# Late clip in the closing loop, state decay and gate earlier in short slots, B and C products behind the output product

### Which function is being tuned?

```python
# mamba: 128 heads of 64, 8 groups with state size 128, chunks of 128 tokens
proj = hidden @ in_proj_w.T                 # gate | x, B, C | dt
hBC = silu(causal_conv4(x, B, C) + conv_b)
dt = softplus(dt + dt_bias); A = -exp(A_log)
Y_diag = ((C B^T) * exp(segment_sum(A dt))) @ (x dt)     # in a chunk
states = carried over chunks with exp(sum of A dt)
Y_off = (C @ states) * exp(cumsum(A dt))
y = rms_norm(Y_diag + Y_off + D x) * norm_w * silu(gate)
attn = y @ out_proj_w.T
# feed-forward on the normed result, xf = x / 128
inter_q = trunc(clip(silu(xf @ w_gate.T) * (xf @ w_up.T) * 128, -128, 127))
down = inter_q @ w_down.T
out = trunc(clip(down * 128, -128, 127))
x = x + layernorm(out)
```

### What does the change do?

Four places are edited. On GpSimd, in the slots of chunks 1 to 6 that have no unit, the state decay goes from the end of the slot to the place behind the mask, ahead of the sum of squares and `unit_low`. On VectorE, in slots without a unit, `gate_silu` comes before `z_low` instead of after it. On TensorE, the two products of B and C leave `to_tokens` and go behind `project_out`. In the closing loop ScalarE takes magnitude and sign straight from the product in PSUM, the clip to -128..127 is one operation behind the truncation, GpSimd makes a shift and ScalarE applies the norm.

```diff
@@ -453,6 +453,12 @@
 
                 pool.sem_inc(sem["waited"], 1)
 
+            def decay_state(hs, c, tb):
+                pool.wait_ge(sem["yoff"], 7 * hs + c)
+                pool.wait_ge(sem["s_new"], 7 * hs + c)
+                pool.tensor_tensor(heads(state[:, :]), heads(state[:, :]), per_head(tb[:, 3, c, :]),
+                                   ALU.mult).then_inc(sem["s_dec"], 1)
+
             def out_scale(hs):
                 pool.wait_ge(sem["raw_in"], 16 * (2 * hs + 2))
                 carry_wait()
@@ -551,6 +557,9 @@
                         if c < NCH - 1 or more:
 
                             mask(n + 1, (c + 1) % 2, 8 * g + (8 * half + c + 1) // 2 + 1)
+                        unit = c in UNIT_SLOTS and UNIT_SLOTS.index(c) < units(half, last)
+                        if 0 < c < NCH - 1 and not unit:
+                            decay_state(hs, c, tb)
                         if not start and n <= SLOTS - NCH:
                             square_sum(n - 1, (c - 1) % NCH, n <= NCH)
                         s = split_in(c, half, last)
@@ -566,12 +575,8 @@
                             out_low(hs)
                         if 2 <= c < 2 + XT and more:
                             gate_low(hs + 1, c - 2)
-                        if 0 < c < NCH - 1:
-                            k = 7 * hs + c
-                            pool.wait_ge(sem["yoff"], k)
-                            pool.wait_ge(sem["s_new"], k)
-                            pool.tensor_tensor(heads(state[:, :]), heads(state[:, :]), per_head(tb[:, 3, c, :]),
-                                               ALU.mult).then_inc(sem["s_dec"], 1)
+                        if 0 < c < NCH - 1 and unit:
+                            decay_state(hs, c, tb)
                         if last and half == 1 and c >= 2:
                             first_scale(c - 2)
                             if c >= 3:
@@ -999,7 +1004,7 @@
                         hs = 2 * g + half
                         start = first and half == 0 and c == 0
                         unit = UNIT_SLOTS.index(c) if c in UNIT_SLOTS and UNIT_SLOTS.index(c) < units(half, last) else None
-                        if not start:
+                        if not start and unit is not None:
                             z_low(n - 1)
                         if unit is not None:
                             no = unit_no(g, half, unit)
@@ -1013,6 +1018,8 @@
                             gate_silu(3)
                         if n + XT < PARTS:
                             gate_silu(n + XT)
+                        if not start and unit is None:
+                            z_low(n - 1)
                         if unit is not None:
                             taps(conv_no(no), w, dst, (3,))
                         if c > 0:
@@ -1108,16 +1115,18 @@
                 product(bank[:, tokens], [((unit_wh[no % 2][:, k, :], unit_wl[no % 2][:, k, :]),
                                            (xt_h[:, k, tokens], xt_l[:, k, tokens])) for k in range(KT)])
 
-            def to_tokens(n, c, par, g):
+            def to_tokens(c, par):
                 sl = slice(c * CHUNK, (c + 1) * CHUNK)
                 for i in range(XT):
                     mm = pe.transpose(p_tr[:, i * 128:(i + 1) * 128], xch[par][:, i, sl], ident[:, :])
                 mm.then_inc(sem["xtr"], 1)
-                if par == 0:
-                    if n > 0:
-                        pe.wait_ge(sem["gate_silu"], n + XT)
-                    pe.matmul(p_bg[:, 0:128], b_ch[:, sl], c_ch[g % 2][:, sl], start=True, stop=True)
-                    pe.transpose(p_bg[:, 128:256], b_ch[:, sl], ident[:, :]).then_inc(sem["bg"], 1)
+
+            def group_products(n, c, g):
+                sl = slice(c * CHUNK, (c + 1) * CHUNK)
+                if n > 0:
+                    pe.wait_ge(sem["gate_silu"], n + XT)
+                pe.matmul(p_bg[:, 0:128], b_ch[:, sl], c_ch[g % 2][:, sl], start=True, stop=True)
+                pe.transpose(p_bg[:, 128:256], b_ch[:, sl], ident[:, :]).then_inc(sem["bg"], 1)
 
             def square_total(k):
                 pe.wait_ge(sem["ssq"], SLOTS - NCH)
@@ -1239,7 +1248,8 @@
                                 gate_part(1)
                                 pe.wait_ge(sem["unit_done"], PRE - 1 - POOL_UNITS)
                                 pe.wait_ge(sem["p_done"], POOL_UNITS)
-                                to_tokens(0, 0, 0, 0)
+                                to_tokens(0, 0)
+                                group_products(0, 0, 0)
                                 gate_part(2)
                                 gate_part(3)
                         elif c > 0:
@@ -1272,7 +1282,7 @@
                             if c == NCH - 1:
                                 pe.wait_ge(sem["unit_done"], conv_no(unit_no(g, half, units(half, last))))
                             pe.wait_ge(sem["xtok"], n + 1)
-                            to_tokens(n + 1, (c + 1) % NCH, (half + (c + 1) // NCH) % 2, g + (half + (c + 1) // NCH) // 2)
+                            to_tokens((c + 1) % NCH, (half + (c + 1) // NCH) % 2)
                         if last and half == 1 and c >= 1:
                             square_total(c - 1)
                         if not start:
@@ -1281,6 +1291,8 @@
                             if not (first and half == 0 and c == 1):
                                 pe.wait_ge(sem["acc"], n - 1)
                             project_out(n - 1)
+                        if (half + (c + 1) // NCH) % 2 == 0 and n + 1 < SLOTS:
+                            group_products(n + 1, (c + 1) % NCH, g + (half + (c + 1) // NCH) // 2)
                         if last and half == 1 and c >= 3:
                             input_transpose(c - 3)
             groups(pe, group)
@@ -1377,6 +1389,9 @@
             for c in range(NCH):
                 pool.wait_ge(sem["f_veps2"], c + 1)
                 pool.tensor_tensor(rstd[:, c:c + 1], veps[:, c:c + 1], mhalf[:, c:c + 1], ALU.pow).then_inc(sem["f_rstd2"], 1)
+                pool.wait_ge(sem["f_rstd2"], c + 1)
+                pool.tensor_scalar(shift[:, 0, c:c + 1], mv[:, c, 0:1], rstd[:, c:c + 1], -1.0, ALU.mult, ALU.mult
+                                   ).then_inc(sem["f_shift2"], 1)
                 pool.wait_ge(sem["f_ln"], c + 1)
                 pool.tensor_tensor(acc[:, c, :], acc[:, c, :], x1[:, c, :], ALU.add).then_inc(sem["f_out"], 1)
 
@@ -1409,11 +1424,25 @@
                 act.activation(sign[:, :], v[:, :], ACT.Sign).then_inc(sem["f_sign"], 1)
             down_high(0, 0, 0)
             tiles(act, tile)
+
+            def out_norm(c):
+                act.wait_ge(sem["f_shift2"], c + 1)
+                act.activation(acc[:, c, :], acc[:, c, :], ACT.Identity, bias=shift[:, 0, c:c + 1], scale=rstd[:, c:c + 1]
+                               ).then_inc(sem["f_ln"], 1)
+
+            act.wait_ge(sem["f_q"], FT)
             for c in range(NCH):
-                act.wait_ge(sem["f_dv"], c + 1)
                 s = slice(512 * (c % 2), 512 * (c % 2) + 512)
-                act.activation(mag[:, s], v[:, s], ACT.Abs).then_inc(sem["f_dabs"], 1)
-                act.activation(sign[:, s], v[:, s], ACT.Sign).then_inc(sem["f_dsign"], 1)
+                act.wait_ge(sem["f_down"], c + 1)
+                if c >= 2:
+                    act.wait_ge(sem["f_dover"], c - 1)
+                act.activation(mag[:, s], psum[:, (c + 4) % 8, :], ACT.Abs, scale=128.0).then_inc(sem["f_dabs"], 1)
+                if c >= 2:
+                    act.wait_ge(sem["f_dq"], c - 1)
+                act.activation(sign[:, s], psum[:, (c + 4) % 8, :], ACT.Sign).then_inc(sem["f_dsign"], 1)
+                if c:
+                    out_norm(c - 1)
+            out_norm(NCH - 1)
 
         @block.vector
         def _(dve):
@@ -1443,41 +1472,17 @@
             tiles(dve, tile)
             dve.wait_ge(sem["f_q"], FT)
 
-            def clip_top(c):
+            for c in range(NCH):
                 s = slice(512 * (c % 2), 512 * (c % 2) + 512)
-                dve.wait_ge(sem["f_down"], c + 1)
-                if c >= 2:
-                    dve.wait_ge(sem["f_dsign"], c - 1)
-                    dve.wait_ge(sem["f_dq"], c - 1)
-                dve.tensor_scalar(v[:, s], psum[:, (c + 4) % 8, :], 128.0, 127.0, ALU.mult, ALU.min).then_inc(sem["f_v"], 1)
-
-            def clip_bottom(c):
-                s = slice(512 * (c % 2), 512 * (c % 2) + 512)
-                dve.wait_ge(sem["f_v"], FT + c + 1)
-                dve.tensor_scalar(v[:, s], v[:, s], -128.0, None, ALU.max).then_inc(sem["f_dv"], 1)
-
-            def norm_int8(c):
-                dve.wait_ge(sem["f_rstd2"], c + 1)
-                dve.tensor_scalar(acc[:, c, :], acc[:, c, :], mv[:, c, 0:1], rstd[:, c:c + 1], ALU.subtract, ALU.mult
-                                  ).then_inc(sem["f_ln"], 1)
-
-            clip_top(0)
-            clip_bottom(0)
-            for c in range(NCH):
```

(15 more changed lines are left out.)

### What did one profiled run look like?

How to read it: one execution, slowest core, us unless ns; L and a number is a source line. 1 busy time by engine, 2 the same in 40 slices (tenths; PEclk the granted TensorE clock), 3 DMA queues, 4 the chain that set the end, 5 groups by cost and what they waited for, 6 DMA issues and landing times. The chain is left out here.

```text
span 1853.6 us, 28577 instructions
## 1 busy us (share of the span) xinstructions
PE 1790.4 (97%) x9796; PEld 1415.6 (76%) x9796; DVE 1489.7 (80%) x2088; ACT 987.1 (53%) x2103; POOL 1253.8 (68%) x1195
## 2 busy tenths in 40 slices
PE   6999999999999999999999999999999999988996
PEld 5777777777777777777777777777777777776884
DVE  6688787887887887888788888887888878785778
ACT  5565555565555555555556565555555555543431
POOL 3766768677676767676768677676777776753433
PEclk9999999999999999999999999999999999999998
DMA  3432233232323232332323332323223323412211
GB/s 110 145 100 95 91 103 98 94 100 82 113 78 106 89 111 94 97 98 94 106 90 96 108 101 63 112 97 106 86 97 112 97 89 102 127 41 74 68 35 46
DMA packets 115167, 173.67 MB, mean 94 GB/s; under 512 B 13008, under 2 KB 76880, under 8 KB 110928
## 3 DMA queue, kind: packets, MB, share of 16 engines
q1 hardware_dynamic: 115024, 171.85, 29.4%
HBM read 166.44 MB, written 5.24 MB: 93 GB/s over the span
## 5 line engine op out<-in xcount | busy, mean ns | idle before, releaser
L635 ACT ACTIVATE abc<-abc,tabs 128x128 f32<-128x128 f32 x1024 | 312.7, 388 | 35.0 <-POOL abc L494 35.0
L819 DVE SCALAR_TENSOR_TENSOR xch<-psum,cw,xch 128x1023 f32<-128x1023 f32 x186 | 238.0, 1280 | 84.2 <-ACT xch L602 81.9
L1078 PE MATMUL psum<-xt_h,unit_wh 128*128 128x512 f32 (+1 forms) x664 | 260.8, 393 | 2.5 <-DVE xt_l L303 1.4
L1078 PE MATMUL psum<-xt_h,unit_wl 128*128 128x512 f32 (+1 forms) x664 | 258.5, 389 | 0.0
L1078 PE MATMUL psum<-xt_l,unit_wh 128*128 128x512 f32 (+1 forms) x664 | 258.3, 389 | 0.0
L494 POOL TENSOR_SCALAR_AFFINE_SELECT abc<-abc 128x1024 f32<-128x1024 f32 x128 | 173.2, 1353 | 108.6 <-DMA abc<-acs_scratch 108.5
L548 POOL TENSOR_TENSOR xdt<-xtok,tabs 128x512 f32<-128x512 f32 x128 | 194.1, 1516 | 59.4 <-ACT xtok L640 59.3
L846 DVE TENSOR_TENSOR abc<-abc,gb 128x1024 f32<-128x1024 f32 x128 | 214.8, 1678 | 23.4 <-ACT gb L643 21.0
L544 POOL TENSOR_TENSOR xdec<-xtok,tabs 128x512 f32<-128x512 f32 x112 | 138.0, 1232 | 119.3 <-ACT xtok L640 119.1
L1078 PE MATMUL psum<-out_wh,zt_h 128*128 128x512 f32 x512 | 213.9, 418 | 3.3 <-DVE zt_l L862 3.2
L1078 PE MATMUL psum<-xt_h,gate_wh 128*128 128x512 f32 x512 | 206.6, 403 | 0.0
(11 more groups left out here) (180 smaller groups left out, 4157.4 us busy)
## 6 DMA issues: line engine op xcount, KB each, us to landing
abc<-acs_scratch SPq DMA_DIRECT2D x128, 512.0 KB, 4.5
row_decay<-decay_scratch SPq DMA_DIRECT2D x224, 128.0 KB, 3.2
unit_raw<-w_unit SPq DMA_DIRECT2D x79, 256.0 KB, 2.8
raw<-w_out SPq DMA_DIRECT2D x16, 1026.0 KB, 7.6
raw<-w_gate SPq DMA_DIRECT2D x16, 1024.0 KB, 4.8
f_raw<-w_unit SPq DMA_DIRECT2D x20, 256.0 KB, 2.7
down_raw<-w_down SPq DMA_DIRECT2D x11, 256.0 KB, 3.0
acc<-x SPq DMA_DIRECT2D x2, 1024.0 KB, 6.6
```

The lines of the kernel that those rows point to most:

```text
L635: last = act.activation(abc[c % 2][:, h, :], abc[c % 2][:, h, :], ACT.Exp, bias=tabs[half][:, 0, c, h:h + 1])
L819: dve.scalar_tensor_tensor(dst[:, j:TOK], prod[:, 0:TOK - j], w[:, 3 - j:4 - j], dst[:, j:TOK], ALU.mult, ALU.add).then_inc(sem["tap"], 1)
L1078: mm = pe.matmul(dst, a, b, start=(first and i == 0), stop=(last and i == n - 1))
```

### What were the times without the change?

| | |
|---|---|
| median of three runs | 1855.31 us |
| profiled execution, its own time | 1855.33 us |
| its span | 1853.6 us |
| granted TensorE clock, mean | 0.991 |
| TensorE (PE) busy | 1790.4 us, 97% |
| VectorE (DVE) busy | 1489.7 us, 80% |
| GpSimd (POOL) busy | 1253.8 us, 68% |
| ScalarE (ACT) busy | 987.1 us, 53% |

### What did the forecast say?

TensorE, busy for 97% of the span, was taken to bound the main loop. The sum was 1855.3 + 20 (late weights) - 7 (close) = 1868 us, put at 1867 as part may hide, with a range of 1848 to 1877.

### Faster or slower?

The kernel now needs 1.6% more time.

The changed kernel took 1886.06 us (median of four runs, 1882.06 to 1886.43) against 1856.21 us for the kernel before in the same rounds: 1.0157 times, 95% interval 1.014 to 1.0175. It is slower by about 30 us. The forecast was 1867 us with a range up to 1877, so the time lies outside the range, and the loss is 2.5 times the one forecast.

A forecast was written before the change was run, and what follows sets the result against it.

The forecast's parts named there:

- The early state decay makes the next unit's weights late: Short slots of chunks 2 and 5: the 1.04 us decay delays the next unit, 2.9 us a group, 20 us in all.
- a margin of 0.1 us: Odd half-steps, chunks 2 and 5: GpSimd ends the weights' low half at 1018.96, the unit's first matmul starts about 1019.05.
- The gate ahead of the low part of z costs 0.3 us in chunk 7: Main loop, chunk 7: the gate moved ahead of the low part of z may cost 0.3 us.
- The products of B and C behind the output product save about as much as the gate costs: Main loop: moving the product of B and C back saves about as much as the gate's 0.3 us.
- The close gains 7 us: Closing loop: magnitude and sign read from the product gain about 7 us, with a tail about 1 us longer.
- The sum of VectorE's pieces: Closing loop over chunks: VectorE's work comes to about 4.4 us, against a round trip of 5.42 us before.
- Nothing comes back from the 3 us that VectorE gains by the earlier decay: Short slots: VectorE is freed by some 3 us but then idles before the next taps, so no gain.

### Why was the prediction half right?

The main cause of the 30 us is that two operations were put in front of work whose results TensorE takes just in time. This happens in the short slots, chunks 2, 5 and 7, which hold no convolution unit. With both put back, and all the rest of the change kept, the kernel took 1846.6 us instead of 1886.1, so these two reorderings cost 39.5 us. With only the decay early it took 1867.5 us, with only the gate early 1871.4 us. Times by slot below are means of six groups of B and C (a group is two half-steps of eight slots), against the kernel before unless said otherwise.

- **The early state decay makes the next unit's weights late, some 20 us.** Right, in mechanism and size. The prediction read a margin of 0.1 us between GpSimd's subtraction and the unit's first matmul, against a decay of 1.04 us. It put the loss in chunks 2 and 5 at 2.9 us a group; with only the decay early it was 2.85. In odd half-steps it was 0.98 to 0.99 us a slot, where 0.9 to 1.0 was forecast; in even ones 0.21 and 0.67, where 0.15 and 0.8 was. The 20 us were added up a little low, as 7.5 groups of 2.9 us are 21.8. By the whole time the decay alone cost 20.8 us (1867.5 less 1846.6).
- **The gate ahead of the low part of z costs 0.3 us in chunk 7, and nothing is counted in chunk 2.** This is the step that failed. Without the early decay the gate order cost 24.8 us (1871.4 less 1846.6), and 18.6 us with it. Against the kernel with both put back it cost 0.6 to 0.8 us in each of chunks 2 and 7, 2.8 us a group, and nothing in chunk 5. In chunk 7 of even half-steps the gate must wait for ScalarE's tanh, 0.57 us, and then takes 0.6 us more, while z had been ready to go. With the whole change the output product (that of the chunk before, with the output weights) started at 2.45 us into that slot instead of 1.44. In chunk 2 of an odd half-step the gate order moves the output product by 0.7 us. It is 1.0 us with the early decay too, as the subtraction for z then runs beside the decay and takes 1.39 us instead of 1.08. The prediction gave the gate a cost of 0.3 us, when the operation behind it made an operand that TensorE needed at once. In the kernel before, TensorE took it 0.15 us after its end in chunk 2 and 0.4 us after it in chunk 7. The same 0.15 us lies between the two where TensorE plainly waits for z, so chunk 2 had no margin at all.
- **The products of B and C behind the output product save about as much as the gate costs.** The sign was right, the size too small, and the gain was hidden by the other edits. With them and the new close alone, the kernel took 1846.6 us against 1854.3 with the close alone: 7.7 us off. They save 0.50 us in chunk 2 of even half-steps and 0.57 in chunk 7 of odd ones, because there TensorE no longer waits for a gate ahead of the output product. The forecast had the saving in chunk 2 inside its 0.15 us, and 0.3 us for the rest.
- **The two losses add up to less than their sum**, 39.5 us instead of 45.6, as in chunk 2 both delay the same start. The sum of the prediction had no such term, since it had only one of the losses.
- **The close gains 7 us.** Wrong in size: it gained 2.4 us in the trace, and 1854.3 against 1855.8 us when it was the only change, which can't be told apart. The sum of VectorE's pieces, 4.4 us a chunk, held no wait of the new clip for GpSimd. The clip takes 0.43 us alone and 1.40 us in the seven chunks in which GpSimd's residual add runs at the same time, so a chunk takes 5.09 us, not 4.4. With the clip reading PSUM, where it takes 0.69 us, a chunk took 4.38 us and the close 51.3 instead of 58.2 us, 7.0 less.
- **Nothing comes back from the 3 us that VectorE gains by the earlier decay.** Right: that wait of VectorE for GpSimd's decay fell from 120.0 to 16.9 us in total, and beside the kernel with both put back no slot got shorter by more than 0.05 us.

The range ended at 1877 us, and its upper side had room for one loss. The second was as large as the first. The kernel with only the decay early took 1867.5 us and so hit the forecast of 1867, but by luck: the close gave 4.6 us less than forecast, and about 4 us came back from the moved products in chunk 7 (an estimate, 0.53 us in each of 7.5 groups), which the sum had set off against the gate.

### What carries over to other kernels?

When an operation is moved forward in an in-order queue, list everything it now stands in front of, and look for each of those up in the trace of its consumer. In this kernel a decay of 1.04 us was put before an operand that landed 0.1 us ahead of its use on the engine that bounds the loop, and it cost 0.98 us. A wait of the moved operation for a third engine is added on top, as the gate's 0.57 us for the tanh was. An idle time removed elsewhere, 103 us of it here, is no gain unless it stood ahead of such an operand. A bundle of edits should be run apart: here one of four gained 7.7 us and was buried under two that lost 39.5.

### What did the runs show of the hardware?

One operation of VectorE, 128x512 floats from SBUF with two constants (the clip), took 0.43 us beside an idle GpSimd and 1.40 us when GpSimd's two-input add had started 0.42 us before it; it ended 0.28 us after the add did. From PSUM it took 0.69 us with the add beside it. The subtraction for the low part of z, with two inputs in SBUF, takes 0.68 us at best and took 1.39 us beside the state decay on GpSimd. It ended 0.55 us after the decay. Both ends come sooner after GpSimd's operation than a full length of their own (0.28 against 0.43 us, 0.55 against 0.68); why is left open. The profile counts all of this as busy time, so VectorE's 1510.5 us holds such waits.

The Trainium skill, "SBUF — State Buffer", section "Who interferes with whom", says that an operation of VectorE in a two-port mode, or one with two SBUF inputs, contends with GpSimd for a shared port pair, and that whoever comes first holds it for the whole instruction. By that rule the clip from SBUF, if it runs in such a mode, should wait out the add, and the PSUM form should not. No run shows the mode itself; the traces here agree with both, by 1.40 and 0.69 us.
